# Two-layer recurrent / attention kernel: attention units 42 chain steps apart from step 326, the last softmax placed ahead of an output, three outputs formed by VectorE

### What is the reference?

```python
xn = layernorm(x)
# layer 0: s is a recurrence over the 512 tokens
state = tanh(p_t + state); s_t = sigmoid(gate_t) * state
g = silu(layer0_ffn(xn))          # small attention, then 2 of 8 experts
x = x + s * g
xn = layernorm(x)
# layer 1: per token, attention over 16 heads of 64
attn = softmax(einsum('blhd,blgd->blhg', q, k + pos) / 8)
s = einsum('blhg,blgd->blhd', attn, v).reshape(...) @ w_out + b_out
g = silu(layer1_ffn(xn))          # one expert for each sequence, picked by its last token
x = x + s * g
```

### Which lines change?

Unit 0's projections are tied to step 326 and not 340, and units are 42 steps apart, not 50; the steps of the pieces inside a unit are drawn in to fit. Gating of chunks 0 and 1 is tied to other steps. Turning chunk 3's state moves behind unit 3's values, and its normed tokens are turned inside unit 4's projections. DVE centres unit u+1's scores ahead of unit u's output, and for the last unit does the whole softmax there. The outputs of units 5, 6 and 7 are formed by DVE.

```diff
-UNIT_STEP = 340
-UNIT_STEPS = 50
+UNIT_STEP = 326
+STATE_STEP = (277, 304)
+UNIT_STEPS = 42
-XN2_UNIT = (2, 3)
+XN2_UNIT = (2, 4)
-Z_TANH_STEP = (276, 280, 302, 350)
-PREP_STEP = (281, 290, 330, 365)
+PREP_STEP = (266, 270, 322, 370)
...
# tensor: experts' loop: router(3) and gate(0) at i == 19, gate(1..3) at 20..22, turn_state(0) at 23,
# turn_xn2(0) and turn_state(1) at i == 27 (were 28)
...
                     for n in range(4):
                         project_v(u + 1, n)
+                    if u == XN2_UNIT[1]:
+                        turn_xn2(3)
...
-                if u == STATE_UNIT[1]:
-                    turn_state(3)
...
                 values(u, 1, 1)
+                if u == STATE_UNIT[1]:
+                    turn_state(3)
...
                 attention_out(u)
-                if u == XN2_UNIT[1]:
-                    turn_xn2(3)
...
-                    yield from until(UNIT_STEP + 4 * quad + 4)
+                    yield from until(UNIT_STEP + 3 * quad + 4)
...
-                    yield from until(128 * (c + 1) + 10)
+                    yield from until(STATE_STEP[c])
...
+            def gated_output(u):
+                m = [0, 0]
+                for j in range(2):
+                    s = tile_of(s_all, 2 * u + j)
+                    dve.wait_ge(s_free, 2 * u + j + 1)
+                    m[j] = own(nc.vector.tensor_tensor(s, s, tile_of(z1, 2 * u + j), ALU.mult))
+                    yield 0.28
+                for j in range(2):
+                    s = tile_of(s_all, 2 * u + j)
+                    dve.wait_ge(vec, m[j])
+                    nc.vector.tensor_tensor(s, s, tile_of(x_tok, 2 * u + j), ALU.add).then_inc(y_done[u], 1)
+                    yield 0.28
...
-                    yield from probs(u)
                     if u + 1 < UNITS:
+                        yield from probs(u)
...
                         if u == STATE_UNIT[1]:
+                            yield from until(T)
                             yield from prep_state(3)
...
                         yield from block_scores(u + 1)
-                    yield from until(unit_step(u, 48))
+                        yield from centre(u + 1)
+                        if u + 2 == UNITS:
+                            yield from probs(u + 1)
+                    yield from until(unit_step(u, 42))
                     yield from output(u)
-                    if u + 1 < UNITS:
-                        yield from centre(u + 1)
-                    if u == XN2_UNIT[1]:
-                        yield from evac_xn2T(3)
+                    if u > FFN_UNIT:
+                        if u == FFN_UNIT + 1:
+                            dve.wait_ge(gates_done, 1)
+                        yield from gated_output(u)
```

More of the change, by code:

```diff
@@ L98, in outputs_after @@
     if u == FFN_UNIT + 2:
-        return (2, 3, 4)
-    return (5, 6, 7)
+        return (2, 3, 5)
+    return (4, 6, 7)
 def unit_step(u, steps):
@@ L338, in build @@
         gated = sem("output_step")
-        y_done = sem("tile_output_ready")
+        y_done = [sem(f"unit_output_ready{u}") for u in range(UNITS)]
         gates_done = sem("output_gates_ready")
@@ L406, in y_store @@
             def y_store(u):
-                sp.wait_ge(y_done, 2 * u + 2)
+                sp.wait_ge(y_done[u], 2)
                 sp.dma_start(out[u].rearrange("b p d -> p b d"),
@@ L584, in output @@
                 gp.wait_ge(gated, 2 * u + b + 1)
-                nc.gpsimd.tensor_tensor(s, s, tile_of(x_tok, 2 * u + b), ALU.add).then_inc(y_done, 1)
+                nc.gpsimd.tensor_tensor(s, s, tile_of(x_tok, 2 * u + b), ALU.add).then_inc(y_done[u], 1)
             for u in range(UNITS):
@@ L604, in _ @@
                 for late in outputs_after(u):
-                    for b in range(2):
-                        output(late, b)
+                    if late <= FFN_UNIT:
+                        for b in range(2):
+                            output(late, b)
         @block.tensor
@@ L771, in _ @@
                     router(3)
+                    gate(0)
                 if i == 20:
-                    gate(0)
+                    gate(1)
                 if i == 21:
-                    gate(1)
+                    gate(2)
                 if i == 22:
-                    gate(2)
+                    gate(3)
                 if i == 23:
-                    gate(3)
+                    turn_state(0)
                 if i == 24:
-                    turn_state(0)
                     proj_px(3)
-                if i == 28:
+                if i == 27:
                     turn_xn2(0)
@@ L1080, in front @@
                 yield from copy(("h2T", 3), h2T, cols0[:, 4:5], cols0[:, 3:4])
-                for c in range(CH):
+                for c in range(2):
                     yield from until(GATE_STEP + 7 * c)
                     yield from gate_tanh(c)
-                for c in range(CH):
+                    yield from z_tanh(c)
+                for c in range(2, CH):
+                    yield from until(GATE_STEP + 7 * c)
+                    yield from gate_tanh(c)
+                for c in range(2, CH):
                     yield from until(Z_TANH_STEP[c])
@@ L1168, in units @@
                         for quad in range(4):
-                            yield from until(unit_step(u, 12 + 4 * quad))
+                            yield from until(unit_step(u, 10 + 3 * quad))
                             yield from q_copy(u + 1, quad)
@@ L1174, in units @@
                         for j in range(2):
-                            yield from until(unit_step(u, 25 + 4 * r + 2 * j))
+                            yield from until(unit_step(u, 22 + 3 * r + 2 * j))
                             yield from turned_copy(u, r, j)
                     for r in range(2):
-                        yield from until(unit_step(u, 33 + 3 * r))
+                        yield from until(unit_step(u, 29 + 3 * r))
                         yield from o_copy(u, r)
@@ L1678, in units @@
                             yield from v_copy(u + 1, n)
-                        yield from until(unit_step(u, 13))
+                        if u == XN2_UNIT[1]:
+                            yield from evac_xn2T(3)
+                        yield from until(unit_step(u, 10))
                         yield from k_copy(u + 1, 0)
-                    yield from probs(u)
                     if u + 1 < UNITS:
+                        yield from probs(u)
                         for quad in range(1, 4):
-                            yield from until(unit_step(u, 13 + 4 * quad))
+                            yield from until(unit_step(u, 10 + 3 * quad))
                             yield from k_copy(u + 1, quad)
@@ L1693, in units @@
                             yield from chosen()
-                        yield from until(unit_step(u, 36))
+                        yield from until(unit_step(u, 33))
                         yield from block_scores(u + 1)
-                    yield from until(unit_step(u, 48))
+                        yield from centre(u + 1)
+                        if u + 2 == UNITS:
+                            yield from probs(u + 1)
+                    yield from until(unit_step(u, 42))
                     yield from output(u)
-                    if u + 1 < UNITS:
-                        yield from centre(u + 1)
-                    if u == XN2_UNIT[1]:
-                        yield from evac_xn2T(3)
+                    if u > FFN_UNIT:
+                        if u == FFN_UNIT + 1:
+                            dve.wait_ge(gates_done, 1)
+                        yield from gated_output(u)
                     if u == FFN_UNIT:
```

### What did one profiled run look like?

One profiled execution on the slowest core, in us unless ns is written; L12 is line 12 of the kernel. 1 busy time (PEld: TensorE's weight loads), 2 busy tenths in 40 slices (PEclk: granted clock), 3 DMA queues, 4 the chain that ended last, 5 costly groups with the idle time before them and its releaser, 6 DMA issues.

```text
span 492.3 us, 13522 instructions
## 1 busy us (share of the span) xinstructions
PE 404.7 (82%) x5364; PEld 304.0 (62%) x5364; DVE 283.1 (57%) x1113; ACT 225.7 (46%) x908; POOL 164.7 (33%) x213
## 2 busy tenths in 40 slices
PE   2566499995987999994877888979989889999855
PEld 1124276753863776673737757768778756787744
DVE  1687758596356674677778376663736224726220
ACT  1334463548344745564545447373523532625212
POOL 4197704074112580034304203451341500323351
PEclk9858699999897999998898899999999999999978
DMA  7900000000000000000036617053452530353700
GB/s 215 402 12 1 2 0 1 1 0 1 0 3 0 2 0 2 1 1 1 2 87 129 133 34 141 3 130 47 94 83 67 108 88 0 89 111 87 121 9 26
DMA packets 44051, 27.46 MB, mean 56 GB/s; under 512 B 35411, under 2 KB 40532, under 8 KB 43476
## 3 DMA queue, kind: packets, MB, share of 16 engines
q1 hardware_dynamic: 43988, 26.60, 23.2%
HBM read 17.16 MB, written 9.44 MB: 54 GB/s over the span
## 4 chain that ended last, share of the span: by engine, by line
PE 44%; issue 18%; DVE 18%; ACT 8%; POOL 5%; DMA 5%; SPq 1%; POOLq 0%; ACTq 0%; DVEq 0%
PE bank L704 10%; PE bank L714 9%; DVE bank L1716 4%; PE bank L887 4%; DMA v_by_token<-xn_tok 4%; PE bank L807 3%; ACT state L1194 3%; PE bank L898 3%; PE bank L642 2%; PE bank L868 2%; POOL sums_words L574 2%; PE bank L648 2%; PE bank L620 2%; DVE x L1546 2%; PE bank L658 1%
## 5 line engine op out<-in xcount | busy, mean ns | idle before, releaser
L1194 ACT ACTIVATE state<-bank 128x4 f32<-128x4 f32 x512 | 91.2, 178 | 129.0 <-DVE bank L1716 125.3
L1716 DVE TENSOR_TENSOR bank<-bank,state 128x4 f32<-128x4 f32 x511 | 84.9, 166 | 87.9 <-ACT state L1194 83.3
L574 POOL TENSOR_TENSOR sums_words<-sums_words,own_token 128x512 f32<-128x512 f32 x32 | 32.6, 1050 | 164.1 <-DVE sums_words L1603 164.1
L714 PEld LDWEIGHTS bank<-w,hg_words 128*128 128x128 f32 x512 | 63.8, 196 | 15.4 <-issue 14.9
L704 PE MATMUL bank<-hnT,w 128*128 128x512 f32 x128 | 67.5, 645 | 6.7 <-ACT hg_words L1096 6.7
L807 PE MATMUL bank<-xn2T,w_qkv 128*64 128x128 f32 x1024 | 63.1, 283 | 8.0 <-ACT heads_words L1108 5.1
L807 PEld LDWEIGHTS bank<-xn2T,w_qkv 128*64 128x64 f32 x1024 | 58.7, 143 | 16.3 <-DVE xn_tok L1613 9.1
L714 PE MATMUL bank<-w,hg_words 128*128 128x128 f32 x512 | 64.1, 280 | 0.3 <-ACT hg_words L1096 0.3
L1096 ACT ACTIVATE hg_words<-bank 128x256 f32<-128x256 f32 x128 | 48.3, 382 | 16.2 <-PE bank L704 15.8
L1108 ACT ACTIVATE heads_words<-bank,bqk 128x128 f32<-128x128 f32 x128 | 39.2, 368 | 15.8 <-PE bank L807 15.8
L455 POOL TENSOR_TENSOR rstd<-var,exps 128x4 f32<-128x4 f32 x12 | 12.3, 1022 | 94.0 <-DVE var L1227 94.0
(11 more groups left out here) (143 smaller groups left out, 564.4 us busy)
## 6 DMA issues: line engine op xcount, KB each, us to landing
v_by_token<-xn_tok SPq DMA_DIRECT2D x16, 512.0 KB, 5.2
w<-v_by_token SPq DMA_DIRECT2D x64, 128.0 KB, 3.7
w<-in_w SPq DMA_DIRECT2D x2, 1024.0 KB, 9.0
w_qkv<-in_w_qkv SPq DMA_DIRECT2D x1, 1536.0 KB
ew<-in_experts SPq DMA_DIRECT2D x4, 257.5 KB, 3.0
x_tok<-in_x SPq DMA_DIRECT2D x4, 256.0 KB, 3.7
w_out<-in_w_out SPq DMA_DIRECT2D x1, 1024.0 KB
out_x<-hnT SPq DMA_DIRECT2D x8, 128.0 KB, 3.3
```

The source lines that it names most:

```text
L574: nc.gpsimd.tensor_tensor(pex[:, j, r].rearrange("p n (a g t) -> p (n a g) t", a=2, t=TB), sc1[:, j, r].rearrange("p n g -> p (n g)").unsq ...
L714: mm = pe.matmul(bank[3 + i % 2][:, b * D:(b + 1) * D], hg[:, (FT * i + f) % 4, b * P:(b + 1) * P], w2[:, e, f, :], start=(f == 0 and b == ...
L1194: nc.scalar.activation(state[:, t // P, :, t % P], PX[t // P % 2][:].rearrange("p (b t) -> p b t", b=B)[:, :, t % P], ACT.Tanh).then_inc(c ...
L1716: nc.vector.tensor_tensor(now, now, prev, ALU.add).then_inc(chain_sum, 1)
```

### How fast was the old version?

| what | value |
|---|---|
| time, median of 3 (lowest, highest) | 489.09 us (487.97, 493.41) |
| profiled execution, its own time | 494.18 us |
| profiled execution, span | 492.3 us |
| granted TensorE clock, mean over the span | 0.932 |
| PE busy | 404.7 us (82%) |
| DVE busy | 283.1 us (57%) |
| ACT busy | 225.7 us (46%) |
| POOL busy | 164.7 us (33%) |
| first and last tanh of the chain (L1194) start | 14.1 us, 341.6 us |

### Faster or slower?

The kernel now needs 3.5% less time.

| | before | changed |
|---|---|---|
| time, median (runs; lowest to highest) | 491.21 us (4; 487.97 to 493.41) | 473.44 us (4; 472.38 to 476.20) |
| ratio to the kernel before, 95% interval | | 0.9652 [0.9572, 0.9732] |
| profiled execution, own time and span | 494.18 us, 492.3 us | 476.20 us, 474.4 us |
| PE busy | 404.7 us (82%) | 399.2 us (84%) |
| granted TensorE clock, mean | 0.932 | 0.948 |

The kernel became 17.8 us faster by the medians and 17.9 us by the two spans. Each profiled execution was 2.8 to 3 us above its kernel's median, so the spans compare well with each other.

What follows compares the result with a forecast made beforehand. The prediction took TensorE to bound the kernel from unit 0 on, with idle time imposed by the chain's steps. Gains of 5.7 + 6.0 + 5.0 + 0.8 = 17.5 us from 489.1 us gave 471.6 us, range 465 to 479.

Steps and rivals of the forecast that it cites:

- The start of unit 0: Before unit 0, where TensorE idles 5.93 us: starting 14 chain steps earlier at 0.41 us a step gains 5.7 us.
- a proviso: Ahead of unit 0: the 5.7 us of the earlier start hold as long as chunk 1's state is ready then.
- The periods of the units: Units 0 to 2 beside the chain: each period falls from 29 to 27 us, 2.0 us each, 6.0 us together.
- the term for the third unit: Unit 2, last of the three counted beside the chain: its period shortens by 2.0 us, from 29 to 27 us.
- The last softmax: At the end, TensorE's 5.52 us wait for the last unit's softmax and spreading mostly hides behind unit 6's output projection: 5.0 us.
- The last output: After the last DVE addition: 1.8 us of output work becomes 1.0 us with four DVE instructions, 0.8 us gained.
- the units held at 29 us: Beside the chain: denser copies stretch the chain's steps, so units keep 29 us periods; that gives 477.6 us.
- a wait for chunk 3: Unit 4's projections: chunk 3's turned state and normed tokens hold TensorE and DVE some 23 us, giving 495 us; slower: 0.03.
- the part beside the chain: Unit 0's earlier start, 5.7 us, and the shorter periods of units 0 to 2, 6.0 us: 11.7 us predicted.

### Why was the prediction right, and where a step was off?

The prediction was 471.6 us with a range of 465 to 479 us, a gain of 17.5 us from 489.1 us; measured were 473.44 us and a gain of 17.8 us from 491.21 us. The main cause is the step schedule. Before, unit 0 and each unit beside the recurrence were held back to fixed steps of the chain, and TensorE, which bounds that stretch, stood idle until they came: in the same 29 us it was busy for 24.98 us before and for 27.09 us after. With unit 0 tied to step 326 and not 340, units 42 steps apart and not 50, and the steps inside a unit drawn in, the output projection of unit 3 starts at 353.00 us and not at 366.37 us. With all these steps put back and all else kept, the ratio to the kernel before rises from 0.9652 to 0.992, which is 13 of the 17.8 us, give or take 4 us. The rest is the end of the kernel, where the last softmax and the last output come earlier.

**The start of unit 0.** It was counted as 14 steps at the free tick of 0.41 us, 5.7 us, from the 5.93 us of idle time ahead of unit 0. Two things in that were wrong. The idle time was no wait for unit 0's step: TensorE waited for GpSimd's norm of chunk 1, which ended at 232.37 us, 0.1 us before the turn. That chunk 1's state has to be ready was in the prediction, as a proviso and not as the cause. The kernel before with only chunk 1's early work added took 493.39 us, ratio 1.0067; the wait of 5.93 us became one of 9.32 us for ScalarE's copies, held until step 344. With step 340 alone put back into the changed kernel it took 479.70 us, and unit 0's output projection started 7.4 us later. So the step was needed; that the early chunk 1 was needed too is argued from the trace and was not run. And the price of a step was too low: those 7.4 us are 15 steps of the chain (407 and 392 made at the two starts), 0.49 us a step.

A term was missing beside it. The steps inside unit 0 were drawn in as well, and the prediction counted nothing for that. With units 50 steps apart and the old steps inside a unit, but the early start kept, unit 0's output projection started 7.2 us later, and TensorE's wait for the copies of its turned probabilities was 3.74 us and not 0.24 us. The two do not add up: with both put back it started 10.7 us later, at 283.92 us. From before to after it moved by 8.4 us, and the 5.7 us of the prediction stand against the two together.

**The periods of the units.** Counted were 2.0 us for each of units 0 to 2, 6.0 us, with 27 us as the period that TensorE can reach; that figure was the length of a window that had been chosen, not a period between two events. Between the output projections of units 0, 1, 2 and 3 the periods were 29.17, 29.11 and 26.49 us, and became 26.78, 26.03 and 27.00 us. The first two gained 2.4 and 3.1 us, more than was counted, and the third lost 0.5 us: the chain ended at 341.6 us in the kernel before, early in that period, which was short already. The sum is 5.0 us. With 50 steps and the old steps inside a unit put back they were 29.6, 29.1 and 26.1 us and the kernel took 480.48 us. The mechanism was right and its limit about 1 us too high; the term for the third unit was wrong. Start and periods together were 13.4 us at unit 3, and 11.7 us were predicted.

**The last softmax.** Counted were 5.0 us. TensorE's wait ahead of turning unit 7's probabilities fell from 5.52 to 1.08 us, 4.4 us, and the distance between the output projections of units 6 and 7 from 21.49 to 16.34 us, 5.15 us. With the softmax put back behind unit 6's output the wait was 5.52 us again, the distance 20.63 us, 4.3 us above the changed kernel's, and the kernel took 480.60 us.

**The last output.** Counted were 0.8 us. From the end of the bias row's addition to the last output instruction it went from 1.81 to 0.79 us, 1.0 us; with these outputs back on GpSimd it was 1.80 us, and the kernel took 475.09 us, a difference that the times alone do not separate from nothing.

**What did not happen.** Neither were the units held at 29 us, though the chain's steps did stretch from 0.58 to 0.65 us, nor was there a wait for chunk 3: its tokens are turned inside unit 4's projections at 360.35 us, with no idle time shown in front. The sum of the parts in the trace, 13.4 + 5.15 + 1.0 = 19.6 us, is above the 17.9 us between the spans, as units 4 to 6 lost 1.65 us against before: unit 4 gained 2.0 us, for which the prediction had no term, unit 5 lost 3.3 us and unit 6 0.4 us. Of unit 5's loss 3.0 us are one pause of TensorE, 3.97 us where the kernel before has 0.99 us at the same place. So the gain was forecast to 0.3 us partly by luck: the part beside the chain was too small by 1.7 us, and that pause took more than this away again.

### What carries over to other kernels?

Where work is tied to the steps of a serial chain, the step numbers are a schedule that can leave the bounding engine idle; draw them in until that engine is nearly full, and expect no more than that, as the steps get longer with the work in them. Before pricing an earlier start, look for every wait behind the idle time: here a late input held unit 0, and behind it stood the step number that would have held it anyway; making only the input early gave nothing (493.39 us, where the kernel before had a median of 490.32 us). At the end of a kernel, look for work that an in-order queue holds behind a result it doesn't need; moving the last softmax ahead of an output was worth 4.4 us of wait for three lines.

### What did the runs show of the hardware beyond that?

**VectorE waits beside GpSimd.** In the changed kernel VectorE forms unit 6's output while GpSimd spreads unit 7's probabilities. The pair of multiplications at 456.85 us took 1.77 us and the pair of additions behind it 2.17 us, where the same pairs take 0.48 us each at the end, with GpSimd idle:

```profile
456.39 4.17 POOL L575 TENSOR_TENSOR sums_words<-sums_words,own_token 128x512 f32<-128x512 f32 x4 [9.34 <-DVE sums_words L1609]
456.45 0.49 DVE L1626 TENSOR_TENSOR hnT<-bank,rows 128x128 f32<-128x128 f32 x2
456.85 1.77 DVE L1636 TENSOR_TENSOR hnT<-hnT,x 128x128 f32<-128x128 f32 x2
458.55 2.17 DVE L1641 TENSOR_TENSOR hnT<-hnT,x_tok 128x128 f32<-128x128 f32 x2
```

L1626, one of whose inputs is in PSUM, kept its 0.49 us. It cost next to nothing here: GpSimd's own four instructions took 4.17 us, against 4.03 us in the kernel before. The Trainium skill, "SBUF — State Buffer", section "SBUF: two separate sides", says that a VectorE operation with two SBUF inputs and a GpSimd operation that reads SBUF take a port pair as an exclusive lock for a whole instruction. The trace agrees: two VectorE additions took 2.17 us, 1.09 us each, about as long as one of GpSimd's instructions beside them, 4.17 / 4 = 1.04 us.

**Pauses of TensorE without a releaser.** In unit 5, among the same score matmuls and with nothing waited for that the profile shows, TensorE paused for 0.99 us in the kernel before, 3.97 us in the changed one, 3.15 us with step 340 put back and 2.33 us with the outputs on GpSimd. With units 50 steps apart, or with the last softmax put back, it was 0.99 us, and 1.27 us with the early chunk 1 alone and with both step numbers put back. The longest, in the changed kernel:

```profile
425.65 1.12 PE L858 MATMUL bank<-heads_words 64*64 64x64 f32 x30 [3.97 <-issue]
```

What they come from stays open. This one place differs by up to 3 us between profiles, so a difference below 3 us between two single profiles says little unless the rows that make it are found.
